# Two attention layers over a graph on one core: when the parts of q and k, the shift and the first adjacency are sent

## The chip, the cores and the metric

The kernel runs on one core of one Trainium2 chip. The metric is device time in microseconds of one execution. Five engines matter: TensorE (PE), VectorE (DVE), ScalarE (ACT), GpSimd (POOL) and SyncE (SP), the last of which only issues DMAs here. The median of three runs of the kernel before is 806.86 us (804.32 to 813.14).

## The reference

For each of 8 batches there are 1024 nodes with 128 features and an adjacency matrix of 1024 x 1024 zeros and ones. Cut to what matters:

```python
def layer0(x, adj):                      # 8 heads of 16
    q, k, v = heads(x @ Wq), heads(x @ Wk), heads(x @ Wv)
    scores = where(adj > 0, q @ k.T / sqrt(16), -1e9)
    return unheads(softmax(scores) @ v) @ Wo + bo

def layer1(x, adj):
    h = x @ W.T
    e = leaky_relu((h @ a1)[:, None] + (h @ a2)[None, :], 0.2)
    return softmax(where(adj > 0, e, -9e15)) @ h

x = layernorm(x + layer0(x, adj))
x = layernorm(x + layer1(x, adj))
```

## The kernel before

**Units.** The work of a batch on the first layer is cut into 64 units. A unit is 128 keys by 512 queries for two heads: TensorE scores it (line 439) into one of three PSUM slots of 128 x 1024, ScalarE takes the exponential (line 652) into one of twelve tiles `weights`, VectorE multiplies by the mask (line 866), and TensorE adds the product with the values to `acc` (line 481, once for four units, in two halves). For the units marked "m" in `MASKED_BY` TensorE adds the mask to the scores itself (line 451) and VectorE has nothing to do. Eight units share a quarter of the keys, and the mask of such a quarter comes from one of the four adjacency pieces of a batch.

**The order by hand.** Every engine walks over batches b = -1 to 9 and positions 0 to 63. At a position it does its part of unit (b, position) and then the jobs that its table names there: `SP_AT`, `PE_AT`, `ACT_AT`, `POOL_AT`, `DVE_AT`. An entry ("q", 1) at position 19 means: the projection q of batch b + 1. Each engine is a queue in order; a job that waits holds everything behind it on that engine. The second layer of a batch runs in the tables of the next two batches (`atts`, `out0` to `out7`, the norms).

**q, k and their stacks.** The scores are taken with two-part f16 numbers. For the next batch TensorE projects k and q into two PSUM slots (line 538). ScalarE writes the first part and the squares (lines 675, 676). VectorE writes the second part (`split`, line 908), which releases the slot (`taken`). All four ScalarE operations count up one semaphore, `part0_made`, once for each of k and q. From the squares TensorE forms `cc` (line 547), VectorE a maximum, ScalarE the row `negshift` (line 682). SP writes the shift row and the parts to DRAM (lines 350, 344) and reads them back in another layout as `qst` and `kst` (lines 369, 374): the stacks. Six loads count up `stack_in`, for which unit 0 of the batch waits. A job placed in a slot waits until that slot's previous user has released it, by `ring_plan`, which gives the slots in the order of TensorE's program.

**Around them.** SP's order in a batch is xT of the next batch, shift, parts of q, parts of k, the shift row's loads, x, the q stack, the k stack, and the stores. The load of x waits until the previous batch's normed rows are made (`x1_made`). GpSimd adds the bias to x (`residual`), then loads the next batch's adjacency pieces (`load_adjacency`, line 764), from the third batch on only when the second layer of the batch that used that buffer is through (`atts_made`). VectorE turns a piece into a mask (`make_mask`, line 898). For the first batch all four pieces are issued at the head of GpSimd's program, ahead of the memsets that make the constants; TensorE begins with nine products of ones (line 623) that wait for two of these memsets.

The functions that the change touches:

## Time and profile before

| | before |
|---|---|
| median of three runs | 806.86 us |
| profiled execution | 810.66 us |
| its span | 808.9 us |
| TensorE busy (matmul) | 734.8 us, 91% |
| VectorE busy | 672.5 us, 83% |
| ScalarE busy | 599.3 us, 74% |
| GpSimd busy | 129.4 us, 16% |
| mean granted TensorE clock | 0.969 |

The span runs from the first to the last instruction on the core; the execution's own time is 1.8 us longer. Busy time of TensorE is a model of a pipelined engine. In a line of the timeline the number in brackets is how long the engine had been idle before the instruction, and behind the arrow stands what released it. "issue" means that the profile shows nothing that the engine waited for, or a wait on several things that it cannot name.

### The profile page before, as it was taken

How to read it: one execution, taken by the hardware profiler on the slowest of the kernel's cores; microseconds unless marked ns; L12 is line 12 of the kernel's file. 1: busy time of each engine (PE TensorE's matmuls, PEld its weight loads, DVE VectorE, ACT ScalarE, POOL GpSimd, SP SyncE). 2: the span in 40 equal slices, each digit the busy share in tenths (PEclk: the TensorE clock that was granted, in tenths of full speed). 3: DMA queues.
4: the chain of work that ended last, by engine and by line, in shares of the span. 5: the costliest groups of instructions: out<-in, count | busy, mean ns of one | idle time of the engine just before them, and what ended most of it. 6: DMA issues, size and time to landing. Idle time of an engine off the chain costs nothing.

```text
span 808.9 us, 27161 instructions
## 1 busy us (share of the span) xinstructions
PE 734.8 (91%) x11696; PEld 393.0 (49%) x11696; DVE 672.5 (83%) x1100; ACT 599.3 (74%) x734; POOL 129.4 (16%) x124
## 2 busy tenths in 40 slices
PE   5378988899999999999999999999999899999983
PEld 3222343344545446454555446454555446544873
DVE  3176848989989899799989999799989899898764
ACT  2188968899868896799958896789958797698020
POOL 6000200103010400014010310114010410221031
PEclk9589989999999999999999999999999999999997
DMA  7700760067103831074402831074302830000001
GB/s 149 160 24 4 182 135 2 3 165 125 29 2 101 140 68 41 2 183 68 88 9 84 156 67 41 3 179 76 88 5 85 154 63 19 29 2 16 14 14 42
DMA packets 41470, 56.97 MB, mean 70 GB/s; under 512 B 2561, under 2 KB 19714, under 8 KB 41346
## 3 DMA queue, kind: packets, MB, share of 16 engines
q1 hardware_dynamic: 32642, 38.41, 19.3%
q0 software_dynamic: 8704, 16.78, 13.1%
q8 instruction: 93, 1.52, 0.8%
q14 instruction: 31, 0.25, 0.1%
HBM read 55.05 MB, written 16.91 MB: 89 GB/s over the span
## 4 chain that ended last, share of the span: by engine, by line
PE 76%; issue 8%; DVE 7%; ACT 5%; POOLq 0%; DVEq 0%; POOL 0%; ACTq 0%
PE acc L481 24%; PE slot L439 14%; PE slot L527 13%; PE slot L451 10%; DVE weights L866 3%; ACT weights L652 2%; PE slot L554 2%; PE slot L578 2%; PE slot L568 2%; PE slot L592 2%; PE slot L538 2%; PE slot L600 1%; DVE atts L908 1%; ACT atts L676 1%; DVE atts L883 1%
## 5 line engine op out<-in xcount | busy, mean ns | idle before, releaser
L652 ACT ACTIVATE weights<-slot 128x1024 f32<-128x1024 f32 x512 | 487.4, 1042 | 115.8 <-PE slot L451 66.5
L866 DVE SCALAR_TENSOR_TENSOR weights<-mask,weights 128x1024 f32<-128x1024 bf16 x320 | 386.2, 1242 | 41.1 <-ACT weights L652 38.6
L481 PE MATMUL acc<-weights,vst 64*17 64x512 f32 x4096 | 294.5, 597 | 8.7 <-issue 6.3
L439 PE MATMUL slot<-qst,kst 49*32 49x512 f16 x4096 | 218.0, 386 | 26.1 <-issue 16.3
L439 PEld LDWEIGHTS slot<-qst,kst 49*32 49x32 f16 x4096 | 77.7, 92 | 164.1 <-issue 87.0
L451 PE MATMUL slot<-mask,same 64*32 64x512 bf16 x1536 | 132.0, 386 | 2.7 <-issue 2.7
L527 PEld LDWEIGHTS slot<-hst,atts 128*128 128x128 f32 x896 | 104.3, 191 | 34.5 <-ACT weights L652 18.4
L527 PE MATMUL slot<-hst,atts 128*128 128x129 f32 x896 | 112.9, 279 | 8.9 <-DVE atts L908 8.9
L451 PEld LDWEIGHTS slot<-mask,same 64*32 64x32 bf16 x1536 | 40.2, 91 | 95.6 <-PE slot L439 72.8
L883 DVE SCALAR_TENSOR_TENSOR atts<-turn,hst,mask 128x1024 f32<-128x1024 f32 x64 | 80.8, 1288 | 5.5 <-ACT turn L728 2.3
L800 POOL TENSOR_TENSOR rstd<-vareps,exponent 128x4 f32<-128x4 f32 (+1 forms) x24 | 40.8, 1701 | 265.3 <-DVE vareps L935 264.7
L481 PEld LDWEIGHTS acc<-weights,vst 64*17 64x17 f32 x4096 | 65.9, 93 | 32.7 <-issue 14.6
L819 POOL TENSOR_TENSOR x_sb<-x_sb,bo_all 128x1024 f32<-128x1024 f32 x8 | 20.6, 2580 | 274.8 <-DMA x_sb<-in_x 274.8
L764 POOL DMA_DIRECT2D mask<-in_adjT x32 | 23.8, 746 | 106.7 <-DVE atts L883 106.4
L908 DVE SCALAR_TENSOR_TENSOR atts<-slot,atts 128x1024 f16<-128x1024 f32 x16 | 18.8, 1220 | 26.0 <-ACT atts L676 15.8
L955 DVE RECIPROCAL rout<-slot 128x1 f32<-128x1 f32 x62 | 10.2, 165 | 27.7 <-PE slot L528 25.1
L675 ACT ACTIVATE atts<-slot 128x1024 f16<-128x1024 f32 x16 | 16.4, 1028 | 21.1 <-PE slot L538 21.1
L898 DVE TENSOR_SCALAR mask<-mask 128x2048 bf16<-128x2048 bf16 x32 | 22.5, 704 | 6.8 <-DMA mask<-in_adjT 6.8
L660 ACT ACTIVATE ctxT<-acc,vbias 128x512 f32<-128x512 f32 x32 | 21.7, 726 | 3.6 <-PE acc L481 3.6
L956 DVE SCALAR_TENSOR_TENSOR x<-slot,rout,x 128x128 f32<-128x128 f32 x62 | 21.7, 351 | 2.2
L592 PEld LDWEIGHTS slot<-wh,turn 128*128 128x128 f32 x128 | 15.6, 190 | 11.1 <-ACT weights L652 10.4
L704 ACT ACTIVATE turn<-slot 128x1024 f32<-128x1024 f32 x8 | 8.3, 1039 | 17.1 <-PE slot L584 17.1
(124 smaller groups left out, 600.0 us busy)
## 6 DMA issues: line engine op xcount, KB each, us to landing
mask<-in_adjT POOLq DMA_DIRECT2D x32, 512.0 KB, 5.5
q_scratch<-atts SPq DMA_DIRECT2D x24, 256.0 KB
k_scratch<-atts SPq DMA_DIRECT2D x24, 256.0 KB
qst<-q_scratch SPq DMA_DIRECT2D x16, 384.0 KB
kst<-k_scratch SPq DMA_DIRECT2D x16, 384.0 KB
xT_sb<-in_xT SPq DMA_DIRECT2D x8, 512.0 KB, 4.1
x_sb<-in_x SPq DMA_DIRECT2D x8, 512.0 KB, 6.0
out<-x SPq DMA_DIRECT2D x16, 256.0 KB, 2.4
```

Of the source, the lines that this page charges most:

```text
L439: mm = pe.matmul(ps[VW * i:VW * (i + 1), j * HALF:(j + 1) * HALF], kst[b % 2][rows, p, keys], qst[b % 2][rows, p, cols], start=True, stop= ...
L451: mm = pe.matmul(ps[part, head * HALF:(head + 1) * HALF], same[rows, part], masks[b % 2][rows, t, cols], start=False, stop=True)
L481: mm = pe.matmul(acc[VW * i:VW * i + HD + 1, g * HALF:(g + 1) * HALF], vst[b % 2][rows, t, g * HG + i], weights_of(b, 4 * n + 2 * g + i // ...
L527: pe.matmul(to, att_of(j, k), hst[:, j, 1:D + 2], start=(j == 0), stop=False)
L592: mm = pe.matmul(ps[:, at:at + D + 2], x1T[:, u * 128:(u + 1) * 128], wh[:], **kw)
L652: act.activation(to, ps[:], ACT.Exp, scale=SCALE / GROWN ** 2).then_inc(exp_done, 1)
L764: pool.dma_start(masks[b % 2][:, PT * i:PT * (i + 1)], adjT[b, PT * i * 128:PT * (i + 1) * 128].rearrange("(t p) n -> p t n", p=128)).then ...
L800: pool.tensor_tensor(rstd[i][:, tt], vareps[i][:, tt], exponent[:, tt], ALU.pow).then_inc(rstd_made[k], 1)
L866: dve.scalar_tensor_tensor(out=to.rearrange("p (j n) -> p j n", j=2), in0=masks[b % 2][:, t, c * HALF:(c + 1) * HALF].unsqueeze(1).to_broa ...
L883: dve.scalar_tensor_tensor(out=atts[:, :, j, :], in0=fi_all[:].rearrange("p (q n) -> p q n", q=4), scalar=hst[:, j, 0:1], in1=masks[b % 2] ...
L898: dve.tensor_scalar(at, at, 0.0, BIG, ALU.is_le, ALU.mult).then_inc(masks_made, 1)
L908: dve.scalar_tensor_tensor(out=parts[s][1], in0=slot_of(name, b)[:], scalar=GROWN, in1=parts[s][0], op0=ALU.mult, op1=ALU.subtract).then_i ...
```

## The change

The order becomes q, k for the projections on TensorE and ScalarE and for the splits on VectorE, and each of the two has a semaphore of its own: the split of q waits for the squares of q alone, `cc` for both. On SP the shift goes behind x, and the shift row's loads go behind the k stack. For the first batch GpSimd issues one adjacency piece after its constants and the other three when all six loads of the first stacks have landed. VectorE makes the first batch's second mask not ahead of the batch but at position 3, and the third at position 4.

```diff
@@ -31,17 +31,17 @@
              "msms" "smsm" "msms" "msmm")
 
 SP_AT = {
-    5: [("xT", 1)], 7: [("shift", 1)], 9: [("partsq", 1), ("partsk", 1)], 23: [("stackr", 1)], 25: [("x", 0)],
-    31: [("stackq", 1), ("stackk", 1)], 37: [("store0", -2)], 44: [("store1", -2)],
+    5: [("xT", 1)], 9: [("partsq", 1), ("partsk", 1)], 25: [("x", 0)], 30: [("shift", 1)],
+    31: [("stackq", 1), ("stackk", 1), ("stackr", 1)], 37: [("store0", -2)], 44: [("store1", -2)],
 }
 PE_AT = {
     6: [("out5", -2)], 9: [("ctx1", -1)], 13: [("out7", -2)], 15: [("ctxT", -1), ("out4", -2), ("wo", -1)],
-    19: [("out6", -2), ("k", 1), ("q", 1)], 20: [("out3", -2)], 27: [("out2", -2)], 29: [("cc", 1)],
+    19: [("out6", -2), ("q", 1), ("k", 1)], 20: [("out3", -2)], 27: [("out2", -2)], 29: [("cc", 1)],
     30: [("out0", -2)], 33: [("x1T", -1), ("out1", -2)], 38: [("h0", -1), ("fi", -1)], 39: [("v0", 1)],
     43: [("h1", -1), ("ctx0", 0)], 51: [("v1", 1)],
 }
 ACT_AT = {
-    6: [("acc2", -1), ("acc3", -1)], 15: [("ctxT", -1)], 19: [("k", 1), ("q", 1)], 30: [("cc", 1)], 33: [("x1T", -1)],
+    6: [("acc2", -1), ("acc3", -1)], 15: [("ctxT", -1)], 19: [("q", 1), ("k", 1)], 30: [("cc", 1)], 33: [("x1T", -1)],
     38: [("acc0", 0), ("h0", -1), ("fi", -1), ("acc1", 0)], 39: [("v0", 1)], 43: [("h1", -1)], 51: [("v1", 1)],
 }
 POOL_AT = {
@@ -49,9 +49,9 @@
     40: [("pow3", -2)], 41: [("adj2", 1)], 52: [("adj3", 1)],
 }
 DVE_AT = {
-    3: [("mask2", 0)], 5: [("out5", -2)], 8: [("ctx1", -1), ("mask3", 0), ("keep1", -1)],
+    4: [("mask2", 0)], 5: [("out5", -2)], 8: [("ctx1", -1), ("mask3", 0), ("keep1", -1)],
     9: [("norm3", -3), ("out7", -2)], 13: [("out4", -2), ("wo", -1)], 14: [("stats1", -1)],
-    16: [("out6", -2), ("aggr1", -1)], 18: [("k0", 1), ("q0", 1), ("out3", -2)], 21: [("keep0", -1)],
+    16: [("out6", -2), ("aggr1", -1)], 18: [("q0", 1), ("k0", 1), ("out3", -2)], 21: [("keep0", -1)],
     23: [("norm1", -1)], 24: [("out2", -2)], 25: [("cc", 1)], 26: [("out0", -2)], 27: [("stats3", -2)],
     31: [("out1", -2)], 34: [("stats2", -2)], 35: [("aggr3", -2)], 37: [("xsum", 1)], 38: [("aggr2", -2)],
     39: [("atts0", -1)], 41: [("atts1", -1)], 42: [("ctx0", 0)], 43: [("atts2", -1)], 44: [("atts3", -1)],
@@ -263,7 +263,7 @@
         xb_made = sem("xb_made")
         adj_in = [sem(f"adj{i}_in") for i in range(PIECES)]
         masks_made = sem("masks_made")
-        part0_made = sem("part0_made")
+        part0_made = [sem("q_part0_made"), sem("k_part0_made")]
         parts_out = [sem("q_parts_out"), sem("k_parts_out")]
         kmax_made = sem("kmax_made")
         worst_made = sem("worst_made")
@@ -538,7 +538,8 @@
                         mm = pe.matmul(ps[:, cols], (wq if name == "q" else wk)[:], xT_sb[:, cols], **kw)
                 elif name == "cc":
 
-                    pe.wait_ge(part0_made, 2 * me + 2)
+                    for s in range(2):
+                        pe.wait_ge(part0_made[s], me + 1)
                     if me == 0:
                         pe.wait_ge(pool_step, 4)
                     for s in range(2):
@@ -673,7 +674,7 @@
                             act.wait_ge(full[f"out{t}"], me - 2)
                     s = "qk".index(name)
                     act.activation(parts[s][0], ps[:], ACT.Copy, scale=GROWN)
-                    act.activation(squares[s], ps[:], ACT.Square).then_inc(part0_made, 1)
+                    act.activation(squares[s], ps[:], ACT.Square).then_inc(part0_made[s], 1)
                     return
                 if name == "cc":
                     act.wait_ge(kmax_made, me + 1)
@@ -766,8 +767,6 @@
                                ).then_inc(adj_in[i], 16)
 
             pool.memset(ones[:], 1.0)
-            for i in range(PIECES):
-                load_adjacency(0, i)
             pool.memset(same[:], -GROWN ** 2)
             pool.memset(headsum[:], NORM_WEIGHT).then_inc(pool_step, 1)
             pool.wait_ge(pool_step, 1)
@@ -792,6 +791,7 @@
                 link(pool.memset(pick[VW * i:VW * i + 1], 1.0))
             pool.memset(kst[0][:], GROWN ** 2 / SHIFT_GROWN)
             pool.memset(kst[1][:], GROWN ** 2 / SHIFT_GROWN).then_inc(consts_made, 1)
+            load_adjacency(0, 0)
 
             def inverse_root(b, k):
 
@@ -833,6 +833,10 @@
             pool.wait_ge(unorm_made, 1)
             pool.wait_ge(pool_step, 5)
             pool.tensor_tensor(uroot[:], unorm[:], half[:], ALU.pow).then_inc(uroot_made, 1)
+
+            pool.wait_ge(stack_in[0], 16 * STACK_DMAS)
+            for i in range(1, PIECES):
+                load_adjacency(0, i)
 
             for b in range(-1, B + 2):
                 for pos in range(UNITS):
@@ -900,7 +904,7 @@
             def split(b, s):
                 name = "qk"[s]
                 dve.wait_ge(full[name], b + 1)
-                dve.wait_ge(part0_made, 2 * b + s + 1)
+                dve.wait_ge(part0_made[s], b + 1)
                 if b > 2:
 
                     for t in range(4, T):
@@ -1070,12 +1074,16 @@
                             if name == "out0":
                                 last_rows()
                             continue
+                        if b == -1 and name == "mask1":
+                            continue
                         job(name, me)
                         if me == 0 and name == "q0":
                             spread_weights()
                     if b == -1 and pos == UNITS - 1:
                         square_folded()
                         read_folded()
+                    if b == 0 and pos == 3 and ("mask1", 1) in sum(DVE_AT.values(), []):
+                        job("mask1", 0)
                     if b == 0 and pos == 20:
                         bound_logits()
                     if b == B - 1 and pos == 8:
```

## Rows read from the trace of the kernel before

**Rows 1.** The page's chain that ended last, by engine, shares of the span

```profile
PE 76%; issue 8%; DVE 7%; ACT 5%; POOLq 0%; DVEq 0%; POOL 0%; ACTq 0%
```

**Rows 2.** Timeline of SP's DMA queue, start: start us, issue us, line

```profile
1.27 0.41 SPq L330 DMA_DIRECT2D xT_sb<-in_xT  x1
...
20.65 0.35 SPq L350 DMA_DIRECT2D shift_scratch<-negshift  x1
21.05 2.01 SPq L344 DMA_DIRECT2D q_scratch<-atts  x3
23.10 4.50 SPq L344 DMA_DIRECT2D k_scratch<-atts  x3
...
32.77 0.79 SPq L374 DMA_DIRECT2D kst<-k_scratch  x2
```

**Rows 3.** Timeline of 0 to 60 us, the first units

```profile
42.65 1.48 PE L439 MATMUL slot<-qst,kst 49*32 49x512 f16 x24 [16.34 <-issue]
...
43.34 17.75 ACT L652 ACTIVATE weights<-slot 128x1024 f32<-128x1024 f32 x19 [16.48 <-PE slot L439]
...
49.28 3.50 DVE L866 SCALAR_TENSOR_TENSOR weights<-mask,weights 128x1024 f32<-128x1024 bf16 x3 [0.71 <-ACT weights L652]
...
51.36 1.08 PE L481 MATMUL acc<-weights,vst 64*17 64x512 f32 x16
```

**Rows 4.** Waits of the whole span: us in total, times, longest us

```profile
DVE atts L908 <- issue: 10.2, 5, 2.0
...
PE slot L527 <- DVE atts L908: 8.9, 5, 1.8
...
PE slot L439 <- DVE atts L908: 4.0, 4, 1.8
```

**Rows 5.** Timeline of 60 to 112 us, the projections for batch 1

```profile
66.13 2.36 DVE L908 SCALAR_TENSOR_TENSOR atts<-slot,atts 128x1024 f16<-128x1024 f32 x2 [2.53 <-ACT atts L676]
...
67.41 0.41 PE L439 MATMUL slot<-qst,kst 49*32 49x512 f16 x8 [1.79 <-DVE atts L908]
...
80.49 1.93 SPq L344 DMA_DIRECT2D q_scratch<-atts  x3
```

**Rows 6.** Timeline of 98 to 128 us

```profile
97.38 2.95 POOL L764 DMA_DIRECT2D mask<-in_adjT  x4
...
103.27 1.05 PE L481 MATMUL acc<-weights,vst 64*17 64x512 f32 x5 [3.33 <-issue]
...
105.68 1.02 ACT L652 ACTIVATE weights<-slot 128x1024 f32<-128x1024 f32 x1 [5.22 <-PE slot L439]
105.98 0.69 DVE L898 TENSOR_SCALAR mask<-mask 128x2048 bf16<-128x2048 bf16 x1 [6.34 <-DMA mask<-in_adjT]
```

**Rows 7.** Timeline of 0 to 60 us, GpSimd and the first projections

```profile
1.36 3.06 POOL L764 DMA_DIRECT2D mask<-in_adjT  x4 [0.36 <-issue]
...
4.75 4.21 PE L623 MATMUL acc<-ones 128*128 128x128 f32 x18 [4.75 <-POOL headsum L772]
...
11.62 1.02 ACT L675 ACTIVATE atts<-slot 128x1024 f16<-128x1024 f32 x1 [9.53 <-PE slot L538]
...
15.51 2.36 DVE L908 SCALAR_TENSOR_TENSOR atts<-slot,atts 128x1024 f16<-128x1024 f32 x2 [12.61 <-ACT atts L676]
```

**Rows 8.** Line 330 (xT), 0 to 20 us

```profile
DMA to landing us min/median/max: 3.8/3.8/3.8
```

**Rows 9.** Line 764 (adjacency), 0 to 20 us: issue ns, first and last start us

```profile
L764 POOL DMA_DIRECT2D mask<-in_adjT x4: 727/737/890, 1.4 to 3.7; - x4
...
DMA to landing us min/median/max: 6.9/9.9/13.0
```

**Rows 10.** Line 764, whole span

```profile
DMA to landing us min/median/max: 5.2/5.5/16.2
```

**Rows 11.** Line 764, 60 to 120 us

```profile
L764 POOL DMA_DIRECT2D mask<-in_adjT x4: 723/737/796, 97.4 to 99.6; - x4
...
DMA to landing us min/median/max: 8.6/11.7/16.2
```

## Prediction

> **What bounds the kernel now.** I read the chain of waits first [rows 1]: TensorE carries 76% of the span and "issue" 8%, so over most of the run a pause of TensorE is a pause of the kernel. The question is which pauses the change touches. The timeline shows three kinds. At the start TensorE sits idle until the first score at 42.65 us, which I call T0; its last 16.34 us are one wait for the stacks, sent by SP one after the other [rows 2, 3]. In each of the batches 0 to 6 the two score projections of the next batch hold two of the three PSUM slots until VectorE has split both, and TensorE stands: the waits add up to 12.9 us, of which 8.9 us are five waits of at most 1.8 us ahead of line 527 [rows 4, 5]. And near 100 us, with DMA traffic for the next batch in flight, TensorE stops for 3.33 us in the middle of a group of line 481 [rows 6]. The first batch is different: there ScalarE runs 19 exponentials without a gap, 0.934 us each [rows 3], so what counts is whether ScalarE is kept fed.
>
> **The start: parts before the shift, little adjacency.** Four adjacency issues take GpSimd 3.06 us ahead of the constants for which TensorE's first products wait at 4.75 us [rows 7]. They go, so these products end 3.06 us earlier, at 5.9 instead of 8.96. xT, issued at 1.27, landed 3.8 us later even beside all four pieces [rows 2, 8], at 5.1, so it does not take over the wait. ScalarE's first copy moves from 11.62 to 8.56. Today both splits begin at 15.51, when four ScalarE operations are over; with a semaphore each, the q split begins after two, at 8.56 + 1.94 = 10.5, and ends at 11.75 (half of 2.36 is 1.2); the k split follows the fourth, 12.45 to 13.7. SP's q sends, which stood behind the shift at 20.65 and began at 21.05 [rows 2], begin at 11.8; they take 2.01, so the k sends begin at 13.8 against 23.10, 9.3 us earlier, and find the k split done. The shift was ready at 20.65 and comes 3.06 earlier, at 17.6, before SP is through with the k sends at 18.3: putting it third costs nothing as long as that holds. The k stack was issued 9.67 us after the first k send (32.77 - 23.10) and the first score came 9.88 us after that; kept, these put T0 at 33.4. The two loads of the shift row, so far ahead of the q stack, go behind the k stack; they are small and the 9.9 us of its landing cover them. Not shown by the trace is what the one early quarter of the adjacency costs beside the sends. From below nothing, from above its whole traffic: the first four landed between 1.36 + 6.9 and about 3.7 + 13.0, that is 2.8 us apart [rows 7, 9]. I take 0.6, near the lower end: the piece is issued ahead of the first q send, and some 12 us remain until the k stack goes out. T0 moves by **-8.7 us** (-6.3 to -9.9).
>
> **The late three quarters.** GpSimd now waits for the stacks, then issues three pieces in some 2.2 us. The shortest landing in the trace is 5.2 us and the first of a burst took 6.9 [rows 9, 10]: I take T0 + 6.2, then 2.8 apart, 9.0 and 11.8. Behind the waits for them stands everything that VectorE does. Piece 1 (converted by T0 + 6.9) is needed by TensorE for score unit 8, which today is scored about T0 + 6.8: even. But piece 2 comes right behind it on VectorE, ahead of the units 5 to 7: they begin at 9.0 + 0.7 = T0 + 9.7 instead of T0 + 6.6 (49.28) [rows 3]. Three units of 1.17 us, a mask of 0.69 [rows 6] and three units more: the context products of the units 4 to 7 come at T0 + 13.2, those of 8 to 11 at T0 + 17.4. Between VectorE's last unit and the next exponential lie 1.5 us (a group of context products of 1.08 us [rows 3], scores of 0.41 [rows 5]). ScalarE, done with unit 12 at T0 + 12.8, gets unit 13 at 14.7 (1.9 late) and unit 17 0.5 late; at unit 19 the projections of the next batch come, which ScalarE works on for 3.9 us.
>
> **The first projections of a next batch.** At T0 + 23.5 (66.13) VectorE had been idle for 2.53 us; the first slot came free after 1.2 and TensorE had waited 1.79 [rows 5]. With q alone to wait for, the first release could be 1.9 us earlier, but VectorE now arrives late: its units up to 18 end at T0 + 24.5, and the releases come at 25.7 and 26.9 against 24.7 and 25.9. So late masks and earlier split together make **+1.0 us** against T0. Ends: pieces that land as the shortest row did make it about -2; as the burst at 97 us (8.6, 11.7 and 16.2 after issue) [rows 11], +8.
>
> The Trainium skill, page "SBUF — State Buffer", section "Who interferes with whom" and the box ahead of it, says that a VectorE operation in a two-port mode locks GpSimd out while it writes descriptors, so that a transfer of 620 ns takes 3,100 ns. As an estimate from these figures, three issues would take 9.3 us instead of 2.2, and the sum would be some 5 us worse. This trace differs: the four issues at 97.38 took 723 to 796 ns each [rows 6, 11] with VectorE at work.
>
> **The collision near 100 us.** Today the residual on GpSimd waits for x and holds back the next batch's four pieces until 97.38; VectorE's first mask conversion then waits until 105.98, 6.34 us, while TensorE stops for 3.33 and ScalarE for 5.22 [rows 6]. After the change SP sends the parts right after the splits instead of at 80.49 [rows 5], and x next, with no shift ahead of it: with the sends' 2.01 and 4.50 us from T0 + 25.7 on, the parts are through at T0 + 32. x goes out then, so the residual, which ended just ahead of 97.38 (T0 + 55), ends some 14 us earlier, and the masks have landed when VectorE asks. The DMA wait goes. What is late next is TensorE's own stop: no tile is named for it, it lies inside a group, and it falls into the traffic of the pieces and the stacks; this meeting remains, some 14 us earlier. Bounds: all of ScalarE's 5.22 gained, or 3 lost if both transfers overlap more. I take **-2.0**.
>
> **The later projections.** In batches 2 to 6 VectorE waits 10.2 us in five waits of 2.0 ahead of the splits, so it is free when the q square ends [rows 4]. The q slot is released two ScalarE operations earlier, 1.9 us, and line 527 loses its whole wait of 1.8; its 17 products then run before TensorE asks for the k slot, which is released 1.2 us earlier (if that bound instead, 1.2 would be gained each time, 6.0 in all). Five times 1.8 is **-9.0**. Batch 1, whose wait is half of the 4.0 us ahead of line 439, I leave in the range, since VectorE is busier there. The bounds are 0, if ScalarE or VectorE refills each pause, and -10.9, with batch 1 in full. For the refill speaks that ScalarE's work is not shortened; against it that TensorE is the chain behind each of these.
>
> Sending the later parts, x and stacks earlier costs nothing that I can find: store, xT and stacks keep their order on SP, the wait for x's buffer precedes the one for the shift in time, and GpSimd's later pieces wait for VectorE's line 883 as before.
>
> **The sum** is -8.7 + 1.0 - 2.0 - 9.0 = -18.7 us. The profiled execution of 810.66 us (span 808.9, 1.8 around it) would become 792.0; its own time stood 3.8 above the median of 806.86, so for the runs I predict 806.86 - 18.7 = **788 us**.
>
> **The rivals.** First, the late masks eat the start: pieces that land as those issued at 97.38 did delay the units 5 to 7 by 6.7 us and the next by 7.8, and one stop of TensorE of 3.33 comes on top; +10 in place of +1.0 gives 797. For it: at T0 the xT of the next batch is still in the queue. Against: no stack is then in flight. A lesser form: each issue on GpSimd is held up by the VectorE operation that it meets, 1.17 us, which puts the second piece 2.3 us later and gives 790; 1 in 100, since the issues at 97.38 did not lengthen. (This is the lock of the Trainium skill's page "SBUF — State Buffer", section "Who interferes with whom"; by its figure the second piece would be 4.7 us later.) Second, the released pauses refill: a quarter of the 9.0 remains, 795. For it: ScalarE still has its four operations in a row; against: five waits that name VectorE alone. Third, the start does not move, because the sends are bound by traffic and not by when SP issues them: -2 instead of -8.7, 795; the traffic of the four pieces that leave the stretch speaks against it. Fourth, slower: TensorE's stop inside a group near 100 us comes in each batch, since parts, x and stacks now travel right behind the projections while TensorE runs at its densest. Priced by ScalarE's wait of 5.22 us, it decides from the fourth additional stop on; six make 788 + 31 = 819. For it: the stop came with dense traffic. Against: in the later batches the pieces wait for line 883 and the stacks move away from them.
>
> **How the numbers follow.** Forecast 62 in 100, its own range 781 to 796; late masks 13, held-up issues 1, refilled pauses 11, start that does not move 9, slower 4. Two of the middle ones together (797 + 7 = 804) are "within 1%", which is 799 to 815 and about what a measurement of this kernel can tell from no change. From 780 (most of the better ends together) to 798 lie 8 in 10. Faster by over 1%: 0.86; within 1%: 0.10; slower: 0.04.
>
> **What would show it.** Right: first score near 33.4 us; q sends at 11.8, the k stack near 23.5; VectorE waiting for pieces once or twice shortly after T0 and not near 90 us; no wait of line 527 on line 908. Wrong: k sends that take longer although issued early, VectorE's waits after T0 above 5 us, ScalarE idle in the first 20 units by more than 3 us, new "issue" stops of TensorE, or a pause that moves behind line 527 unshortened.

## The result, and the profile after

The changed kernel takes **776.98 us** (median; 776.08 to 778.64 in 4 runs), the kernel before 805.85 on the same chip (804.32 to 813.14): ratio 0.9627, 95% interval 0.9565 to 0.9689, that is -28.9 us (-25 to -35). The forecast was 788 us, -18.7, in a range from 780 to 798: the direction was right, the gain was larger than the range allowed. The profiled execution after is 776.08 us (span 774.3). The two profiled spans differ by 34.6 us, more than the medians, because the profiled execution of before lay 4.8 above its median and this one 0.9 below its own; what follows splits the 34.6. Where a run of a kernel lay over 1.5% above its fastest, the ratios and medians below leave it out.

The page after: the chain that ended last, the first projections' line in the table of costliest groups (busy time, mean ns, idle before), and the queue with kind "instruction" (packets, MB, share of 16 engines).

```profile
q8 instruction: 93, 1.52, 0.9%
...
PE 84%; issue 5%; ACT 4%; DVE 4%; POOLq 0%; POOL 0%; DVEq 0%; ACTq 0%
...
L527 PE MATMUL slot<-hst,atts 128*128 128x129 f32 x896 | 112.9, 279 | 0.0
```

Against [rows 1] "issue" falls from 8% to 5% and DVE from 7% to 4%; line 527 no longer waits at all.

The timeline of 0 to 62 us after (start, us, engine, line, operation; in brackets the idle time before and what ended it), which answers to [rows 2, 3, 7]:

```profile
1.26 4.21 PE L624 MATMUL acc<-ones 128*128 128x128 f32 x18 [1.26 <-POOL headsum L771]
...
10.16 1.23 DVE L912 SCALAR_TENSOR_TENSOR atts<-slot,atts 128x1024 f16<-128x1024 f32 x1 [7.26 <-ACT atts L677]
...
11.41 2.26 SPq L344 DMA_DIRECT2D q_scratch<-atts  x3
...
13.72 1.94 SPq L344 DMA_DIRECT2D k_scratch<-atts  x3
...
24.59 0.79 SPq L374 DMA_DIRECT2D kst<-k_scratch  x2
...
32.61 1.48 PE L439 MATMUL slot<-qst,kst 49*32 49x512 f16 x24 [13.15 <-issue]
...
33.30 12.25 ACT L653 ACTIVATE weights<-slot 128x1024 f32<-128x1024 f32 x13 [13.28 <-PE slot L439]
...
40.68 0.69 DVE L902 TENSOR_SCALAR mask<-mask 128x2048 bf16<-128x2048 bf16 x1 [1.79 <-DMA mask<-in_adjT]
41.29 3.49 DVE L870 SCALAR_TENSOR_TENSOR weights<-mask,weights 128x1024 f32<-128x1024 bf16 x3
...
46.22 3.77 ACT L653 ACTIVATE weights<-slot 128x1024 f32<-128x1024 f32 x4 [0.66 <-PE slot L439]
...
56.81 1.94 SPq L344 DMA_DIRECT2D q_scratch<-atts  x3
```

Line 870 is the old 866 (the masked weights), 653 the old 652, 902 the old 898, 912 the old 908 (the split), 765 the old 764. The first score stands at 32.61 (before: 42.65), the q sends at 11.41, the parts for batch 1 at 56.81 (before: 80.49 [rows 5]). One profile is one execution: in the kernel x2 further down, whose program up to the first score is that of before, the first score came at 41.34, so between 8.7 and 10.0 us of T0 are the change's.

The waits after, over the span (us in total, times, longest), for [rows 4]:

```profile
PE slot L439 <- issue: 13.2, 1, 13.2
...
PE slot L439 <- DVE atts L912: 2.2, 3, 1.0
...
PE slot L451 <- issue: 0.8, 2, 0.5
```

And the same view of before, two rows that the prediction did not use; they turn out to be the ones that matter:

```profile
PE acc L481 <- issue: 6.3, 4, 3.3
...
PE slot L451 <- issue: 2.7, 2, 2.0
```

These two rows are TensorE standing still inside groups of lines 481 and 451 with no tile named. I call them the stops: 9.0 us before (3.33, the one of [rows 6], then 0.70, 1.74, 1.08 and 2.04; a sixth wait is only 0.15 long), 0.8 after.

The timeline of 58 to 110 us after, for [rows 6]: the residual on GpSimd, the four adjacency issues and the one wait of TensorE on VectorE.

```profile
63.26 1.27 SPq L336 DMA_DIRECT2D x_sb<-in_x  x1
...
70.63 3.29 POOL L819 TENSOR_TENSOR x_sb<-x_sb,bo_all 128x1024 f32<-128x1024 f32 x1 [35.65 <-DMA x_sb<-in_x]
...
73.87 2.88 POOL L765 DMA_DIRECT2D mask<-in_adjT  x4
...
78.46 1.08 PE L481 MATMUL acc<-weights,vst 64*17 64x512 f32 x16 [1.51 <-DVE weights L870]
```

The lead over the kernel before, read at the operation that forms each batch's shift on ScalarE (line 682, after 683): 10.0 us at the first score, 11.6 in batch 0, then 16.2, 18.5, 22.9, 25.9, 29.0, 31.0 in batches 1 to 6, and 34.6 at the end. From batch 0 on it grows in every batch, by 2 to 4.6 us.

### The profile page after: what moved, and what is told of

Its sections match the earlier page's. It is cut to its first block, busy times and chain, and to the rows that moved or that the text cites. A ratio compares the mean times of both kernels' runs of the same rounds, so it can differ in the third digit from the quotient of the medians.

```text
span 774.3 us, 27162 instructions
## 1 busy us (share of the span) xinstructions
PE 725.8 (94%) x11696; PEld 390.2 (50%) x11696; DVE 667.6 (86%) x1100; ACT 600.0 (77%) x734; POOL 133.0 (17%) x124
## 3 DMA queue, kind: packets, MB, share of 16 engines
q8 instruction: 93, 1.52, 0.9%
## 4 chain that ended last, share of the span: by engine, by line
PE 84%; issue 5%; ACT 4%; DVE 4%; POOLq 0%; POOL 0%; DVEq 0%; ACTq 0%
PE acc L481 26%; PE slot L439 14%; PE slot L527 14%; PE slot L451 11%; PE slot L538 3%; ACT weights L653 2%; PE slot L555 2%; PE slot L569 2%; PE slot L593 2%; PE slot L579 2%; PE slot L601 2%; DVE weights L870 1%; PE slot L585 1%; PE slot L620 1%; PE slot L575 1%
## 5 line engine op out<-in xcount | busy, mean ns | idle before, releaser
L481 PE MATMUL acc<-weights,vst 64*17 64x512 f32 x4096 | 289.0, 592 | 6.2 <-ACT weights L653 2.3
L439 PE MATMUL slot<-qst,kst 49*32 49x512 f16 x4096 | 213.6, 383 | 19.6 <-issue 13.2
L819 POOL TENSOR_TENSOR x_sb<-x_sb,bo_all 128x1024 f32<-128x1024 f32 x8 | 22.8, 2853 | 138.4 <-DMA x_sb<-in_x 138.4
```

The source lines that it names most:

```text
L439: mm = pe.matmul(ps[VW * i:VW * (i + 1), j * HALF:(j + 1) * HALF], kst[b % 2][rows, p, keys], qst[b % 2][rows, p, cols], start=True, stop= ...
L481: mm = pe.matmul(acc[VW * i:VW * i + HD + 1, g * HALF:(g + 1) * HALF], vst[b % 2][rows, t, g * HG + i], weights_of(b, 4 * n + 2 * g + i // ...
L819: pool.tensor_tensor(x_sb[:], x_sb[:], bo_all[:].unsqueeze(1).to_broadcast([128, T, D]), ALU.add).then_inc(xb_made, 1)
```

## The experiments

Ratios are to the kernel before, run beside it on the same chip. "T0" is the first score, "stops" are TensorE's waits "issue" of lines 481 and 451 summed, in the profiled execution. Sixteen runs follow, two of them repeats; none leaves computation out.

**The three parts, one at a time, on the kernel before.** First the semaphores and the order q, k:

```diff
-    ... ("k", 1), ("q", 1) ... ("k0", 1), ("q0", 1)
+    ... ("q", 1), ("k", 1) ... ("q0", 1), ("k0", 1)
-        part0_made = sem("part0_made")
+        part0_made = [sem("q_part0_made"), sem("k_part0_made")]
```

> The kernel before with q ahead of k and a semaphore for each, and nothing else: SP's order and the first adjacency as before. What is to be told apart: how much of the gain of 28.9 us (805.85 to 776.98) is the split, and whether TensorE's stops inside a group (9.0 us of waits named issue at lines 451 and 481 in the profile before, 0.8 after) belong to it. Theory 1: the stops come from x and both stacks being read in one stretch of DMA traffic, and this kernel leaves that; TensorE's waits for the splits (12.9 us) fall to under 4, the first score comes about 1.2 us earlier, the stops stay near 8 us; in all about -11 us (0.986). Rival: the stops go with the earlier release of the slots; then they are under 2 us here and the gain is near 19 us (0.976).

Measured: 0.9819 (0.9779 to 0.9859), -14.7 us. T0 is 40.30, and the split waits fall to 2.2, as in the full change, but the stops do not go:

```profile
PE acc L481 <- issue: 8.4, 4, 4.1
PE slot L451 <- issue: 3.2, 2, 2.9
...
PE slot L439 <- DVE atts L909: 2.2, 3, 1.1
```

So the splits do not carry the stops with them (11.6 us here). Of the waits 10.7 us went (8.9 + 4.0 - 2.2), and T0 came 1.0 to 2.4 earlier (against 41.34 and 42.65): 11.7 to 13.1, near the 14.7, so the split term stands at its full price.

Second, SP's table alone:

```diff
-    5: [("xT", 1)], 7: [("shift", 1)], 9: [("partsq", 1), ("partsk", 1)], 23: [("stackr", 1)], 25: [("x", 0)],
-    31: [("stackq", 1), ("stackk", 1)], ...
+    5: [("xT", 1)], 9: [("partsq", 1), ("partsk", 1)], 25: [("x", 0)], 30: [("shift", 1)],
+    31: [("stackq", 1), ("stackk", 1), ("stackr", 1)], ...
```

> The kernel before with the new order on SP alone (parts, x, shift, q stack, k stack, shift row). Theory 1: the first parts go out at 17.9 us when both splits are done, the first score comes near 39.5 us instead of 42.65 (-3); x is read some 10 us ahead of the stacks in each batch, TensorE's stops fall from 9.0 us to under 2 (-7); its waits for the splits stay at 12.9; in all -10 us (0.988), more if the stop near 100 us also frees ScalarE. Rival: the stops are not SP's doing; then -3 us (0.996).

Measured: 0.9761 (0.9725 to 0.9797), -19.4 us, twice what I expected. T0 is 37.39. The split waits stay and the stops all but vanish (0.3):

```profile
PE slot L527 <- DVE atts L908: 8.9, 5, 1.8
PE slot L439 <- DVE atts L908: 4.0, 4, 1.8
...
PE slot L451 <- issue: 0.3, 1, 0.3
```

VectorE's wait of 6.34 us near 100 us [rows 6] is gone here too: no wait for a piece stands in the list of this run.

Third, the first batch's adjacency alone (one piece behind the constants, three behind the stacks, masks two and three at positions 3 and 4):

```diff
-            for i in range(PIECES):
-                load_adjacency(0, i)
...
+            load_adjacency(0, 0)                     # behind the memsets of kst
...
+            pool.wait_ge(stack_in[0], 16 * STACK_DMAS)
+            for i in range(1, PIECES):
+                load_adjacency(0, i)
```

> The kernel before with the first batch's adjacency alone moved: one piece behind the constants, three behind the stacks, masks two and three at positions 3 and 4. Theory: the first products, projections and sends come 3.1 us earlier, the first score near 39.6 us; VectorE waits 2 to 3 us for pieces after it; the stops stay near 8 us; in all -1 to -4 us (0.997). Rival of the prediction (late masks eat the start): the waits for pieces are over 5 us and the kernel is 0 to 4 us slower than before.

Measured: 0.9969 (0.9933 to 1.0004); T0 38.70, stops 7.5; VectorE waits 7.3 us for pieces, 2.0 of them in the first batch (before: 6.8). Nothing that the runs tell from no change. The three parts alone add up to -36.6 us and together gave -28.9. In ratios that is 0.045, each part known to 0.004, against 0.037, known to 0.006: the surplus is little more than these intervals allow, and where the parts overlap is not shown.

**The full change with one part taken back.** With the adjacency as before:

```diff
+            for i in range(PIECES):
+                load_adjacency(0, i)                 # ahead of the constants again
...
-            load_adjacency(0, 0)
...
-            pool.wait_ge(stack_in[0], 16 * STACK_DMAS)
```

> The changed kernel with the first batch's adjacency as before (all four pieces ahead of the constants, masks two and three where they were); semaphores and SP's order as changed. It prices the third part of the change within the whole. Theory: the first products come 3.1 us later, the first score at 35.5 to 36 us instead of 32.6, VectorE's 3.0 us of waits for pieces go; in all +1 to +3 us over the changed kernel (779). Rival (late masks eat the start): it is as fast as the changed kernel or faster, 774 to 777.

Measured: 0.9627 (0.959 to 0.9663), the ratio of the full change. T0 is 34.77 instead of 32.61, but no mask is waited for afterwards: moving the adjacency wins 2.2 us at the first score and gives half or more of it back in the first batch (at its shift the two profiles are 1.0 us apart). With one semaphore and k first again:

```diff
-    ... ("q", 1), ("k", 1) ... part0_made = [sem("q_part0_made"), sem("k_part0_made")]
+    ... ("k", 1), ("q", 1) ... part0_made = sem("part0_made")
```

> The changed kernel with k first and one semaphore for both again; SP's order and first adjacency as changed. It prices the splits within the whole. Theory: TensorE's waits for the splits return to about 12.9 us from 2.2, the first score comes about 2 us later, no stops; in all +12 to +14 us over the changed kernel (790). Rival (the released pauses refill elsewhere): +3 to +6 us.

Measured: 0.9786 (0.9749 to 0.9823), 790.12 us, some 13 above the full change; the split waits are back at 8.9 and 4.0, the stops stay at 1.0. In these kernels the stops go with SP's new order, then. Why?

**Is it x, or the place of the stacks?** Two kernels move x alone: x right ahead of the stacks in the full change, and, in the kernel before, x ahead of the shift from batch 1 on.

```diff
-    25: [("x", 0)], 30: [("shift", 1)], 31: [("stackq", 1), ...
+    30: [("shift", 1)], 31: [("x", 0), ("stackq", 1), ...
```

> The changed kernel with one job moved back on SP: x is loaded between the shift and the q stack, so x and both stacks are one stretch again; parts stay early, semaphores and first adjacency as changed. Theory 1 (TensorE's stops come at the end of an unbroken stretch of x and stacks): waits named issue at lines 451 and 481 rise from 0.8 us to 4 to 9, at 11 to 13 us after x is issued; the time rises by 4 to 10 us over 776.98. Rival 2 (an adjacency piece issued into the stacks' reading): from batch 1 on the pieces are issued 10 us and more after the stacks have landed, so only a stop in batch 0 can return, where all four pieces go out at once: under 4 us, time +0 to +5. Rival 3 (it is the parts, which are now away from the stacks): no stop, +0.

```diff
-    5: [("xT", 1)], 7: [("shift", 1)], ... 25: [("x", 0)],
+    5: [("xT", 1), ("x", 0)], 7: [("shift", 1)], ... 25: [("x", 0)],
...
+                        if name == "x" and (pos == 5) != (me > 0):
+                            continue
```

> The kernel before with one job moved on SP: from batch 1 on x is loaded ahead of the shift and the parts instead of between the shift row and the q stack; semaphores, first batch and all else as before. Theory 1 (a long unbroken stretch of x and stacks holds up whatever brings TensorE its instructions): the stops of batches 1 to 6 (184, 272, 456, 637 us; 5.6 us together) go, the one near 100 us stays, since batch 0 is as before; -4 to -6 us (0.994). Rival 2 (the stops come where an adjacency piece is issued into the stacks' reading): pieces and stacks meet as before, stops and time stay (1.000).

Measured: x1 0.965 (0.9615 to 0.9685) with stops of 1.6, not the 4 to 9 expected; x2 0.9901 (0.9864 to 0.9937) with stops of 5.5, where those of batches 1 to 6 fall from 5.6 to 1.7 but do not go, as I had expected them to. So the place of x changes the stops and is not by itself their cause. A third kernel is the full change with the stacks held until unit 36 of the batch before (k stack 4.6 to 8.7 us after the shift instead of 1.3 to 2.0):

```diff
+                if b > 0:
+                    sp.wait_ge(full["unit"], (b - 1) * UNITS + 37)   # ahead of the q stack
```

> The changed kernel with one wait added on SP: the stacks of batches 1 to 7 are read only when TensorE is through with unit 36 of the batch before, about where they were read in the kernel before; parts and x stay early. Theory 4 (place in the batch: the stacks' reading then ends where the first adjacency piece is issued and where TensorE runs units without large products between): the waits named issue at lines 451 and 481 return to 4 to 9 us, +4 to +8 us of time. Theory 3 (the parts' writing right ahead of x and the stacks makes the stretch long): under 2 us of such waits, +0 to +1 us.

Measured: 0.9598 (0.9561 to 0.9635), stops 0.3. Late stacks alone do not bring the stops back either, and a meeting with the adjacency pieces was out too: in the kernel without the adjacency change one stop ended at 600.00, with no piece in flight. None of these stories about order and place held.

**What the stops have in common.** The timeline of before around one of them (262 to 275 us), and under it the DMA queues of 262 to 271 us and of 271 to 272 us (packets, MB, share of 16 engines):

```profile
262.81 0.79 SPq L374 DMA_DIRECT2D kst<-k_scratch  x2
...
271.54 1.13 PE L481 MATMUL acc<-weights,vst 64*17 64x512 f32 x6
...
274.41 0.63 PE L481 MATMUL acc<-weights,vst 64*17 64x512 f32 x5 [1.74 <-issue]
```

```profile
q1 hardware_dynamic: 1593, 1.84, 107.8%
...
q1 hardware_dynamic: 65, 0.12, 86.0%
q8 instruction: 1, 0.02, 10.4%
```

While the stacks fill the queues (107.8%), not one packet of queue 8 moves; when they thin out, one does. Its record says 271.30 to 272.96, and TensorE goes on at 274.41. Queue 8 moved 1.52 MB in 93 packets; TensorE's stream in the trace (products, weight loads and what its sequencer does) has 23,725 instructions, that is 64 bytes for each, so a packet of 16,384 bytes carries 256 of them: I conclude that queue 8 brings TensorE its own program. I numbered these instructions from 0 in order of their start and cut them into blocks of 256. In all 18 traces of this study every stop longer than 0.16 us (45 of them, five in before) **ends at instruction 193 of a block of 256**. In none of these traces does instruction 193 of block n (from 0) start less than 1.17 us after the landing of the n-th packet of queue 8, which I call the packet due; at a stop it starts 1.17 to 1.73 us after it. The trace does not tell when a packet is asked for. But in before the packets that made the five stops begin to move when TensorE is 134 to 192 instructions into the block, and all others between 95 instructions ahead of it and 117 into it: these five were late, and they landed 7 to 10 us after the k stack was issued. So a stop depends on where in its block TensorE stands when the stacks go out. In us after the k stack's issue, from the traces:

| kernel, batch | packet landed | instr. 192 starts | instr. 193 starts |
|---|---|---|---|
| before, 0 | 9.64 | 7.41 | 11.33 |
| before, 1 | 7.14 | 7.46 | 8.54 |
| before, 2 | 10.15 | 9.27 | 11.60 |
| before, 3 (no stop) | 9.44 | 12.83 | 12.83 |
| before, 4 | 9.22 | 9.08 | 10.74 |
| before, 5 (no stop) | 10.53 | 12.13 | 12.14 |
| before, 6 | 10.20 | 9.08 | 11.51 |
| after, 0 | 11.34 | 13.17 | 13.17 |
| after, 2 | 11.16 | 12.27 | 12.56 |
| after, 4 | 11.09 | 11.73 | 12.58 |
| after, 6 | 10.97 | 11.45 | 12.21 |

Before, TensorE came to that point 7 to 9 us after the k stack in batches 0, 1, 2, 4 and 6, ahead of the packet or just behind it, and 12 to 13 us after it in 3 and 5. After, it comes there 11 to 13 us after it in the four batches of the table, and 12 to 15 in the others: the packet lands no earlier, TensorE needs it later.

**The test: move the position and nothing else.** Tiny products on TensorE ahead of its first unit (40, 96 or 128 of them, each a weight load and a product) shift all that follows by 80, 192 or 256 instructions and change no transfer; 256 is the control, since the positions repeat.

```diff
                 if b == 0 and u == 0:
+                    pe.wait_ge(*free_for("unit", b, u))
+                    for _ in range(96):
+                        pe.matmul(ps[0:32, 0:8], same[0:64, 0:32], same[0:64, 0:8], start=True, stop=True)
                     pe.wait_ge(consts_made, 2)
```

> The kernel before, with 96 tiny products (32x8 into the slot of unit 0, overwritten by that unit) on TensorE while it waits for the first stacks: 192 instructions more, no other change. Theory A (instruction packets): TensorE cannot pass instruction 193 of each 256 until a packet of 16 KB of its own instructions has landed, and a packet that meets the stacks' reading is held until that ends, 8 to 9 us after the k stack's issue; 192 more instructions move these points so that TensorE reaches them 12 to 13 us after that issue in most batches; worked out from the timeline of before, the stops fall from 9.0 us to about 1 to 2, and the time by 8 to 11 us (ratio 0.987). Theory B (the order of SP's transfers or their place in the batch makes the stops): nothing moves, ratio 1.00, stops 9.

> The kernel before with 128 tiny products, 256 instructions more. Theory A: as before, stops 9 to 11 us, ratio 1.00. Were it the extra products (a warmer TensorE, say) that help with 192 instructions, this one would gain as much.

Waits of TensorE, first with 192 more instructions on the kernel before, then with 256 (lines 484 and 454 are 481 and 451 here):

```profile
PE acc L484 <- issue: 0.7, 2, 0.5
```

```profile
PE acc L484 <- issue: 6.9, 4, 4.0
PE slot L454 <- issue: 2.6, 2, 2.0
```

192 instructions: 0.9928 (0.9892 to 0.9963), 801.68 us. 256: 1.0016 (0.9991 to 1.0042), 808.01. T0 is 40.88 and 41.30, the k stack of the first batch at 31.56 in both. SP's order is that of the kernel before in both, so with the order unchanged the position alone takes the stops away or leaves them. Between these two kernels the stops differ by 8.8 us (9.5 and 0.7), the medians by 6.3 and the ratios by 7.1; I had expected 8 to 11 against the kernel before.

> The changed kernel with 40 such tiny products in the same place, 80 instructions more. Theory A: TensorE now reaches the points 7 to 10 us after the k stack's issue, ahead of the held packet; stops of 2 to 5 us in batches 0, 1, 2, 4 and 6, together 15 to 20 us instead of 0.8, and the time rises by 12 to 18 us, to a ratio of about 0.982. Theory B: as the changed kernel, 0.962, stops 1.

> The changed kernel with 128 tiny products, 256 instructions more: the same positions again. Theory A: stops about 1 us, ratio 0.962 to 0.966 (the tiny products hide in a wait of 13 us; up to 2 us later if they fill it). Were the extra products themselves the cost seen with 80 instructions, this one would be slower still.

256 on the changed kernel: 0.9633 (0.9597 to 0.9669), 776.73 us, stops 1.1, as without them. 80: 0.9668 (0.9612 to 0.9724), 782.62 us in the median of three runs from 775.5 to 782.7; a fourth took 787.4, and the trace is of that one. The time decides nothing here (the intervals overlap), so what these stops cost is not shown. The trace shows that they come: 5.9 us in three stops, the longest in batch 4, where TensorE starts instruction 192 at 7.82 us after the k stack and not at 11.73 as in the table's row for after.

```profile
412.41 0.88 SPq L374 DMA_DIRECT2D kst<-k_scratch  x2
...
425.26 1.93 PE L484 MATMUL acc<-weights,vst 64*17 64x512 f32 x13 [4.45 <-issue]
```

The packet landed at 11.5 us after the k stack, the stop ended at 12.85. The size I had forecast, 15 to 20 us, was wrong: in batches 2 and 6 the packet that was due landed 6.0 and 5.0 us after the k stack, ahead of the rest of the reads, and TensorE passed without a stop. When the packet lands is not one value, as I had set it.

**A faster version.** Two pieces of the first adjacency issued ahead of the two large memsets, their masks ahead of the batch and at its position 7:

```diff
+            for i in range(2):
+                load_adjacency(0, i)
             pool.memset(kst[0][:], ...)
...
-            load_adjacency(0, 0)
...
-            for i in range(1, PIECES):
+            for i in range(2, PIECES):
```

> The changed kernel with two adjacency pieces of the first batch instead of one, issued ahead of the two large memsets, into the stretch from about 4 to 11 us in which the DMA engines move nothing; the other two behind the stacks as changed; the second mask is made ahead of the batch and the third at position 7, behind the units 5 to 7. Theory: the first q sends no longer meet a piece, first score 0 to 0.6 us earlier than 32.61; VectorE's waits for pieces fall from 3.0 us to under 0.5 and ScalarE's gaps of 0.66 and 0.23 us go; in all -1 to -2.5 us against the changed kernel (775). Rival: the pieces delay xT, q and k are projected later, and the first score comes 1 us or more later; +0 to +1.

Measured: 0.958 (0.9545 to 0.9616), 773.80 us, T0 31.89, no wait of VectorE for a mask. Both run again side by side on one chip, first this version and then the changed kernel:

> The kernel of g_two_early once more, beside the changed kernel. Theory: its lead of the separate rounds (0.958 against 0.963) stands, 2 to 5 us. Rival: the lead was the difference between two chips; then within 1 us of the changed kernel.

> The changed kernel itself, on the same chip and beside the three others of this round, for a direct comparison and for a second profile. Both theories: 0.963 of before, first score near 32.6 us, TensorE's waits named issue at lines 451 and 481 under 2 us.

0.9572 (0.9534 to 0.9609) against 0.9613 (0.9575 to 0.9651): 774.71 and 777.62 us. Some 3 us faster in the medians; the intervals of the ratios overlap, but the longest of its six runs (776.72) is below the shortest of the other six (777.47). Little of it is T0, which was 32.64 against 32.77 this time; at the shift of the first batch this version leads by 1.9 us. On top of it, the scratch laid out by part, meant to spread one write over all 16 DMA engines:

```diff
-    STACK_DMAS = 6
+    STACK_DMAS = 14
...
-        q_scratch = nc.dram_tensor("q_scratch", [H, 3, HD, N], F16, kind="Internal").ap()
+        q_scratch = nc.dram_tensor("q_scratch", [3, H * HD, N], F16, kind="Internal").ap()
...
```

> The kernel of g_two_early with the scratch laid out by part first, so that a part is one block of 128 rows in DRAM and not 8 blocks of 16 rows; a stack is then read by six loads of 16 partitions instead of two of 48. While parts are written the DMA share stands near 0.5 of the 16 engines, while stacks are read near 1.05. Theory: the writes are spread over only half of the engines by their outer dimension of 8; with 128 rows the share rises towards 1, the k stack goes out about 3 us earlier, the first score comes 1 to 3 us earlier than in g_two_early, time -1 to -3 us. Rival: the writes are bound elsewhere, or eight more issues on SP take back what is gained: share stays near 0.5, time +0 to +3 us.

The q and k stacks are then read by twelve loads of 16 partitions instead of four of 48; the two loads of the shift row stay.

Measured: 0.9569 (0.9527 to 0.961), 774.03: no gain on the version it builds on. Windows (us from the start, length, busy time of PE, PEld, DVE, ACT and POOL, granted clock, DMA share, GB/s), first of the changed kernel, then of this one, each with one while parts are written and one while stacks are read:

```profile
16.00:18.00 2.00, 2.00 (x15) 2.00 (x15) 0.85 (x2) 0.64 (x5) 0.00 (x0) 0.76 0.50 189
28.00:30.00 2.00, 0.00 (x0) 0.00 (x0) 0.00 (x0) 0.00 (x0) 0.00 (x0) 0.50 1.09 181
```

```profile
14.00:16.00 2.00, 2.00 (x4) 0.68 (x3) 1.93 (x4) 0.76 (x1) 0.00 (x0) 0.50 1.03 393
24.00:26.00 2.00, 0.00 (x0) 0.00 (x0) 0.00 (x0) 0.00 (x0) 0.00 (x0) 0.50 1.09 127
```

The writes double, from a share of 0.50 and 189 GB/s to 1.03 and 393, and the k stack goes out at 19.54 instead of 22.69 and 23.45 in the two profiles of the version it builds on. The stacks' loads then move 127 GB/s at a share of 1.09 where the changed kernel has 181, and the first score comes at 31.28 instead of 31.89 and 32.64: most of the gain is given back. The Trainium skill, page "DMA: Bandwidth & Descriptors", section "Queues, rings and completion order", says that one copy is split over at most 16 rings and not always over all; the step from 0.50 to 1.03 agrees.

## Why the prediction was wrong in size

**The chain and the start: right.** The term of -8.7 puts T0 at 33.95 (the 33.4 among the signs leaves out the 0.6 for the adjacency); it came at 32.61, which is -10.0 against the profile of before and -8.7 against x2, whose start is the same. The q sends were forecast at 11.8 (11.41), the k stack at 23.5 (24.59, later). The first score follows the k stack by 8.0 us instead of the 9.88 that I kept from [rows 2, 3], so two errors partly cancel, which is luck. With the adjacency as before that last leg is 8.6 us (34.77 after a k stack at 26.19), so the adjacency explains 0.6 of the 1.9; the rest stays open.

**Late masks: mis-sized.** Forecast +1.0; the lead instead grows by 1.6 us (10.0 to 11.6) up to the shift of batch 0, in which the earlier split counts too. Piece 2 was converted at 40.68 + 0.69 = T0 + 8.8 and not T0 + 9.7, ScalarE's two gaps were 0.66 and 0.23 instead of 1.9 and 0.5, and TensorE's 1.79 of [rows 5] became at most 1.0. The mechanism is as told: VectorE waits for two pieces, 2.1 us in all, and the version with two early pieces takes the waits away and is some 3 us faster. The rival that the pieces would land as late as those at 97.38 is out: line 765 in the window of 20 to 60 us has 5.3, 7.1 and 8.9 us from issue to landing. Nor were the issues held up: 716 to 738 ns each.

**The later projections: right.** Forecast -9.0 for five waits of 1.8; line 527's waits went from 8.9 to 0.0 and nothing refilled them. Where before had no stop, the lead grows by 2.0 us (batch 5 to 6) and 3.0 (batch 3 to 4), near the 1.8 of one wait. For the surplus of the latter there is a row in the timeline of before:

```profile
360.40 2.57 POOL L819 TENSOR_TENSOR x_sb<-x_sb,bo_all 128x1024 f32<-128x1024 f32 x1 [34.91 <-DMA x_sb<-in_x]
360.67 3.39 DVE L866 SCALAR_TENSOR_TENSOR weights<-mask,weights 128x1024 f32<-128x1024 bf16 x1
```

VectorE's operation of 1.22 us took 3.39 beside GpSimd's residual, and there it lay on the chain. The Trainium skill, page "SBUF — State Buffer", section "Who interferes with whom", says that a VectorE instruction with two inputs in SBUF contends with a GpSimd instruction that reads SBUF; this row agrees. After the change the residual still stretches one (3.40 us is the longest of line 870), at another place.

**The step that failed** is the one on the collision, with the sentence on the later sends: "What is late next is TensorE's own stop [...] this meeting remains, some 14 us earlier", taken at -2.0, and "Sending the later parts, x and stacks earlier costs nothing that I can find". The move by 14 us was right (the four pieces were issued at T0 + 41.3 instead of T0 + 54.7), and VectorE's 6.34 us went as foretold. But the stop did not remain. I had looked at one of the five stops, because only that one stands in [rows 6], and priced the other four, 5.6 us, at nothing: they stood in the list of waits and not among the terms. All together went from 9.0 to 0.8, because TensorE now comes to instruction 193 only when the packet has landed. In the profiles the lead grows by 4.6 us from the shift of batch 0 to that of batch 1, the stretch of the collision, where I had taken 2.0. What the stops are worth in time is shown by the two kernels with 192 and 256 instructions: 6.3 to 7.1 us for 8.8 us of stops, so some 6 us for the 8.2 that went here. An estimate from these terms, start -8.7 to -10.0, first batch -1.6, projections -9.0 and stops -6, gives -25 to -27 against -28.9 measured. What is over may lie in VectorE's wait near 100 us and in the residual's meeting at 360 us; no run sizes these two by themselves. The late masks, +1.0 instead of -1.6, are the second term that was mis-sized.

That the stops would *fall* does not follow from the order of the transfers alone: with 80 instructions more in TensorE's program the same order had 5.9 us of them in the execution that was traced. That the change moves TensorE past the late packets is in this sense luck. The position in the block could have been worked out from the trace of before, but the prediction did not look there.

**The rivals.** Late masks, refilled pauses and a start that does not move are out by the rows above. The fourth, a stop in each batch because parts, x and stacks travel together, named the right resource (stops tied to the stacks' traffic) with the wrong sign. It is the case that the 80 instructions bring out in part.

**What stays open.** How the DMA engines choose between queue 8 and the stacks' queue: no run shows the choice itself, only that most packets due in that stretch land at its end and some ahead of it. Why TensorE waits at instruction 193 and not at the end of a block is not shown either. And the spread of single runs (775.5 to 787.4 with 80 instructions) was not followed to its cause.

## What to carry to other kernels

A wait "issue" inside a group, with no tile named, is not noise: sum it over the span, note where it ends, and see what the queue of kind "instruction" moved in the windows ahead of it, before pricing it at nothing. A change that adds or removes a few instructions on a busy engine, or moves a burst of DMA, can win or lose close to 1% by where the two meet (here 0.9928 against 1.0016), so a timing difference of that size wants a control that shifts the instruction stream by a whole block. And a part that wins at the first score has to be followed until the batch ends: of the adjacency's 2.2 us at the first score the total time shows nothing, and the splits' 1.8 in each batch stayed.

## What the runs showed of the hardware that was not expected

By the sizes above TensorE's program comes in packets of 16,384 bytes, 256 instructions, while the kernel runs (93 packets on the page, 1.52 MB), and the page counts them on the same 16 DMA engines as the data. In these traces TensorE never started instruction 193 of a block less than 1.17 us after the landing of its next packet, and stops of up to 4.45 us followed where a packet landed only as the stacks' reads thinned out. And a write that runs at half the engines' share can be doubled (189 to 393 GB/s) without gain, if the layout that allows it makes the reads behind it slower (181 to 127 GB/s at the same share of 1.09).
